# Shared expert's first products beside the ranking, one-hot rows in quarters, residual added by VectorE between tiles

**Profile.** The page is one execution under the profiler, slowest core; times in us unless marked ns, Lnnn a source line. Parts: engine busy times, 40 slices in busy tenths (PEclk is TensorE's granted clock), DMA queues, the critical chain, the costliest instruction groups (busy, mean ns, idle before and its releaser), DMA issues.

```text
span 2010.0 us, 46957 instructions
## 1 busy us (share of the span) xinstructions
PE 1719.2 (86%) x14448; PEld 1259.3 (63%) x14448; DVE 1841.2 (92%) x3060; ACT 1581.0 (79%) x4185; POOL 1581.1 (79%) x1294
## 2 busy tenths in 40 slices
PE   5888888888898999887988999887989998887984
PEld 3556656655666666665666666665666666655884
DVE  4899999997999999988899999998999999996565
ACT  5888888878888888868788888868888888853453
POOL 1898999985788888875788888875888888873674
PEclk8999999989999999989899999989999999998998
DMA  2000000000000000000000000000000000023013
GB/s 54 1 1 0 0 0 0 0 0 1 1 0 0 0 0 0 0 1 1 1 0 0 0 0 0 0 1 1 2 0 0 0 0 0 0 75 110 27 51 95
DMA packets 25810, 21.25 MB, mean 11 GB/s; under 512 B 6166, under 2 KB 22316, under 8 KB 25740
## 3 DMA queue, kind: packets, MB, share of 16 engines
q1 hardware_dynamic: 22988, 14.74, 2.5%
q0 software_dynamic: 2752, 5.64, 1.0%
HBM read 15.46 MB, written 4.92 MB: 10 GB/s over the span
## 4 chain that ended last, share of the span: by engine, by line
PE 34%; DVE 14%; ACT 11%; POOL 9%; issue 8%; DVEq 1%; DMA 1%; POOLq 0%; ACTq 0%; SPq 0%
PE ups L1448 13%; DVE hring L955 7%; POOL gring L399 6%; PE yps L1425 6%; PE mm L1388 4%; ACT U L487 3%; ACT nrm L563 2%; ACT decay L545 2%; PE mm L1380 2%; DVE hring L965 2%; POOL y_rows L448 1%; PE ups L1454 1%; POOL U L441 1%; DVE xD L849 1%; PE mm L1405 1%
## 5 line engine op out<-in xcount | busy, mean ns | idle before, releaser
L399 POOL TENSOR_TENSOR gring<-hring,crep 128x1024 f32<-128x1024 f32 x576 | 1363.7, 2367 | 235.8 <-DVE hring L965 149.2
L487 ACT ACTIVATE U<-v,Bn 128x256 f32<-128x256 f32 x2176 | 896.6, 499 | 0.0
L955 DVE TENSOR_TENSOR_SCAN hring<-decay,hcar,ups 128x512 f32<-128x512 f32 x663 | 794.0, 1261 | 15.5 <-PE ups L1448 15.5
L1448 PE MATMUL ups<-ident,U 128*128 128x128 f32 x4608 | 733.0, 285 | 17.9 <-ACT U L487 6.3
L1448 PEld LDWEIGHTS ups<-ident,U 128*128 128x128 f32 x4608 | 555.3, 151 | 229.4 <-issue 152.4
L965 DVE TENSOR_TENSOR_SCAN hring<-decay,hcar,ups 128x256 f32<-128x256 f32 x978 | 663.8, 729 | 32.8 <-PE ups L1448 16.6
L1425 PE MATMUL yps<-gring,sel 128*32 128x256 f32 x4608 | 373.6, 397 | 116.9 <-POOL gring L399 114.5
L1425 PEld LDWEIGHTS yps<-gring,sel 128*32 128x32 f32 x4608 | 91.6, 109 | 220.0 <-POOL gring L399 175.9
L1388 PE MATMUL mm<-imix,yT 128*128 128x256 f32 x544 | 129.0, 380 | 0.0
L1454 PEld LDWEIGHTS ups<-ident,hcaT 72*128 72x128 f32 x816 | 125.9, 195 | 0.0
L1454 PE MATMUL ups<-ident,hcaT 72*128 (+1 forms) x816 | 116.2, 212 | 0.0
(11 more groups left out here) (252 smaller groups left out, 2117.9 us busy)
## 6 DMA issues: line engine op xcount, KB each, us to landing
decay<-in_We SPq DMA_DIRECT2D x12, 384.0 KB, 6.8
decay<-in_We SPq DMA_DIRECT2D x12, 192.0 KB, 6.6
gring<-y_rows SPq DMA_DIRECT2D x8, 256.0 KB, 4.6
xmid<-in_hidden SPq DMA_DIRECT2D x8, 128.0 KB, 3.1
h_rows<-U SPq DMA_DIRECT2D x4, 256.0 KB, 3.5
out<-xmid SPq DMA_DIRECT2D x8, 128.0 KB, 1.9
U<-h_rows,nx POOLq DMA_INDIRECT x43, 2.8
y_rows<-U,nx POOLq DMA_INDIRECT x43, 2.3
```

What stands on the lines that cost most here:

```text
L399: nc.gpsimd.tensor_tensor(gring[:, g % 4, :, :], hring[:, g % 4, :, :], crep[:, b, q:q + 1, :].to_broadcast([128, 4, T]), ALU.mult).then_i ...
L487: last = A(U[:, q, tt, :, 32 * n:32 * n + 32], v[:, b, tt, :].rearrange("p (k d) -> p k d", k=8), ACT.Copy, scale=Bn[:, b, tt, 4 * q + n:4 ...
L955: V.tensor_tensor_scan(hring[:, g % 4, 2 * k:2 * k + 2, :].rearrange("p j t -> p (j t)"), decay[:, tile // 2, b, :, :].rearrange("p j t -> ...
L1448: last = MM(ups[:, bank, at:at + 128], U[:, q, tt, 4 * blk + j, :], ident[:, :], start=True, stop=not state, is_transpose=True, skip_group ...
```

**Timings so far.**

| what | value |
|---|---|
| time, median of 3 runs | 2007.07 us (2006.34 to 2007.79) |
| the profiled execution's own time | 2011.77 us |
| its span | 2010.0 us |
| mean granted TensorE clock | 0.969 of full speed |
| busy: PE, DVE, ACT, POOL | 86%, 92%, 79%, 79% |
| gathers (POOL L441), 43, mean of one | 1.02 us |
| last scatter (POOL L448) starts | 1987.90 us |

**Reference program.**

```python
def ffn(x, ...):                       # x: 2 x 1024 rows of 128
    def geglu(h):
        a, g = split(h, 2, axis=-1)
        return a * gelu(g)             # exact gelu
    ys = geglu(xf @ Ws1 + bs1) @ Ws2 + bs2          # shared expert, hidden width 256
    logits = (xf @ Wr + br) / 1.5
    top_val, top_idx = top_k(logits, 2)             # 2 of 12 experts per row
    w = softmax(top_val) spread over the 12 experts
    yE = geglu(xf @ We1[e] + be1[e]) @ We2[e] + be2[e]   # hidden width 384
    yr = sum over e of w[:, e] * yE[e]
    return ys + yr
h = layernorm(x) * (1 + cb) + sb
x = x + gb * ffn(h)
```

**Patch.**

- TensorE: `shared_up(2)`, `(3)` and `(4)` now stand beside the transposes of the router weights, ahead of the one-hot products; `(5)` stands behind these, ahead of `shared_down(0)`; `(6)` and `(7)` stand ahead of `shared_down(1)`. `shared_down` runs its four bias products first.
- For the first four of the eight products, ScalarE also copies the linear half with its bias out of PSUM (Identity), and GpSimd multiplies it by the gelu; VectorE does the last four as before. `shg` has four buffers instead of two.
- VectorE builds both one-hot rows by quarters, and TensorE starts on the first quarter.
- The gated addition of the shared output to `xmid` moves from GpSimd, where it stood between the first six gathers and the tile loop, to VectorE, after tiles 6, 9, 12 and 15.

```diff
@@ -41,6 +41,7 @@
 NTL = NASG + NE - 1
 NSH = 2 * NC
 AHEAD = 6
+NSP = 4
 RING = 8
@@ -250,7 +251,8 @@
         hm = uflat[:, 0:4 * TOK].rearrange("p (x d) -> p x d", d=DM)
         xg = uflat[:, 2048:3072].rearrange("p (s d) -> p s d", d=DM)
         yr = uflat[:, 3072:4096].rearrange("p (s d) -> p s d", d=DM)
-        shg = uflat[:, 4096:6144].rearrange("p (c k t) -> p c k t", c=2, k=2)
+        shg = tuple(r.rearrange("p (k t) -> p k t", k=2) for r in
+                    (uflat[:, 4096:5120], uflat[:, 5120:6144], hflat[:, 2 * TOK:4 * TOK], hflat[:, 4 * TOK:6 * TOK]))
         ohhi = uflat[:, 6144:6144 + NASG * NTL].rearrange("p (m j) -> p m j", m=NASG)
         ohlo = gflat.rearrange("p (m j) -> p m j", m=NASG)
         y12 = gflat.rearrange("p (k x d) -> p k x d", k=2, d=DM)
@@ -434,6 +436,10 @@
                     pool.wait_ge(h_mod, c * NB + b + 1)
                     G(hm[:, x, :], hm[:, x, :], each(rows[:, 1, b, :], NT), ALU.add).then_inc(h_row, 1)
+            for n in range(NSP):
+                pool.wait_ge(s_gelu, 2 * n + 2)
+                G(shg[n // 2][:, n % 2, :], shg[n // 2][:, n % 2, :], gel[:, n % 2, :], ALU.mult).then_inc(s_act, 1)
+
             def gather(j):
                 if j >= RING:
@@ -453,15 +459,6 @@
             pool.wait_ge(r_id, 6)
             for j in range(AHEAD):
                 gather(j)
-            for c in range(NC):
-                pool.wait_ge(s_y, c + 1)
-                for b in range(NB):
-                    G(ysh[c][:, :, :].rearrange("p u (w d) -> p (u w) d", d=DM)[:, b * NT:(b + 1) * NT, :],
-                      ysh[c][:, :, :].rearrange("p u (w d) -> p (u w) d", d=DM)[:, b * NT:(b + 1) * NT, :],
-                      each(rows[:, 2, b, :], NT), ALU.mult).then_inc(s_gb, 1)
-                pool.wait_ge(s_gb, NB * c + NB)
-                G(xmid[:, c, :, :], xmid[:, c, :, :], ysh[c][:, :, :].rearrange("p u (w d) -> p (u w) d", d=DM),
-                  ALU.add).then_inc(s_base, 1)
             for j in range(NTL):
                 if j + AHEAD < NTL:
                     gather(j + AHEAD)
@@ -767,7 +764,11 @@
             def shared_gelu(n):
                 act.wait_ge(s_mm, n + 1)
+                if n >= 2:
+                    act.wait_ge(s_act, n - 1)
                 A(gel[:, n % 2, :], ups[:, 2 + n % 2, :], ACT.Gelu, bias=bs1s[:, 2 + n % 2:3 + n % 2]).then_inc(s_gelu, 1)
+                if n < NSP:
+                    A(shg[n // 2][:, n % 2, :], ups[:, n % 2, :], ACT.Identity, bias=bs1s[:, n % 2:n % 2 + 1]).then_inc(s_gelu, 1)
             def shared_y(c):
@@ -802,22 +803,27 @@
                 A(yr[:, j % RING, :], mm[:, j % 2, 0:128], ACT.Copy).then_inc(t_y, 1)
             act.wait_ge(x_in, 16 * N_X)
-            shared_gelu(0)
-            shared_gelu(1)
-            for c in range(NC):
+
+            def weights_T(c):
+
                 act.wait_ge(w_T, c + 1)
                 A(wTs[c], mm[0:NE + 1, c % 2, :], ACT.Copy).then_inc(w_Ts, 1)
+
+            for n in range(3):
+                shared_gelu(n)
+            weights_T(0)
+            weights_T(1)
+            shared_gelu(3)
+            weights_T(2)
+            weights_T(3)
+            shared_gelu(4)
             act.wait_ge(id_mm, 1)
             A(idsb, yps[0:NTL, 0, 0:128], ACT.Copy).then_inc(id_sb, 1)
-            for n in (2, 3):
-                act.wait_ge(s_act, n - 1)
-                shared_gelu(n)
+            shared_gelu(5)
             shared_y(0)
-            for n in range(4, NSH):
-                act.wait_ge(s_act, n - 1)
-                shared_gelu(n)
-                if n == 5:
-                    shared_y(1)
+            shared_gelu(6)
+            shared_gelu(7)
+            shared_y(1)
             x_tile(0)
             x_tile(1)
             shared_y(2)
@@ -1229,10 +1235,9 @@
             def shared_act(n):
-                dve.wait_ge(s_gelu, n + 1)
-                if n >= 4 and n % 2 == 0:
-                    dve.wait_ge(s_dn, n // 2 - 1)
-                V.scalar_tensor_tensor(shg[:, n // 2 % 2, n % 2, :], ups[:, n % 2, :], bs1s[:, n % 2:n % 2 + 1], gel[:, n % 2, :],
+                dve.wait_ge(s_gelu, NSP + n + 1)
+                dve.wait_ge(s_act, NSP)
+                V.scalar_tensor_tensor(shg[n // 2][:, n % 2, :], ups[:, n % 2, :], bs1s[:, n % 2:n % 2 + 1], gel[:, n % 2, :],
                                        ALU.add, ALU.mult).then_inc(s_act, 1)
             dve.wait_ge(r_e, 1)
@@ -1277,18 +1282,17 @@
             dve.wait_ge(r_pos, 11)
             V.tensor_copy(hilof, hilo.bitcast(U32)).then_inc(r_pos, 1)
             dve.wait_ge(r_pos, 12)
-            V.tensor_tensor(ohhi, number[:, 0:NTL].rearrange("p (o j) -> p o j", o=1).to_broadcast([128, NASG, NTL]),
-                            hilof[:, 0, :].rearrange("p (m o) -> p m o", o=1).to_broadcast([128, NASG, NTL]),
-                            ALU.is_equal).then_inc(r_hi, 1)
-            dve.wait_ge(r_hi, 1)
-            V.tensor_tensor(ohhi, ohhi, rowid1.rearrange("p (m o) -> p m o", o=1).to_broadcast([128, NASG, NTL]),
-                            ALU.mult).then_inc(r_hi, 1)
             for q in range(4):
                 m = slice(8 * q, 8 * q + 8)
+                V.tensor_tensor(ohhi[:, m, :], number[:, 0:NTL].rearrange("p (o j) -> p o j", o=1).to_broadcast([128, 8, NTL]),
+                                hilof[:, 0, m].rearrange("p (m o) -> p m o", o=1).to_broadcast([128, 8, NTL]),
+                                ALU.is_equal).then_inc(r_hi, 1)
                 V.tensor_tensor(ohlo[:, m, :], number.rearrange("p (o j) -> p o j", o=1).to_broadcast([128, 8, 128]),
                                 hilof[:, 1, m].rearrange("p (m o) -> p m o", o=1).to_broadcast([128, 8, 128]),
                                 ALU.is_equal).then_inc(r_lo, 1)
-
+                dve.wait_ge(r_hi, 2 * q + 1)
+                V.tensor_tensor(ohhi[:, m, :], ohhi[:, m, :], rowid1[:, m].rearrange("p (m o) -> p m o", o=1).to_broadcast([128, 8, NTL]),
+                                ALU.mult).then_inc(r_hi, 1)
             V.tensor_tensor(passed, ends.rearrange("p (o e) -> p o e", o=1).to_broadcast([128, NTL, NE]),
                             number[:, 0:NTL].rearrange("p (j o) -> p j o", o=1).to_broadcast([128, NTL, NE]), ALU.is_le).then_inc(own, 1)
@@ -1297,8 +1301,7 @@
             dve.wait_ge(own, 2)
             V.tensor_scalar(eid.bitcast(U32), eidf, NE - 1.0, None, ALU.min).then_inc(own, 1)
-            shared_act(0)
-            shared_act(1)
+            shared_act(4)
             dve.wait_ge(id_T, 1)
             V.tensor_scalar(rowu.bitcast(U32), yps[:, 1, 0:NTL], 0.25, None, ALU.add).then_inc(r_id, 1)
             dve.wait_ge(r_id, 1)
@@ -1310,8 +1313,19 @@
             dve.wait_ge(r_id, 4)
             V.tensor_scalar(hidx.bitcast(U32), tok, 0.0, None, ALU.max).then_inc(r_id, 1)
-            for n in range(2, NSH):
+            for n in range(5, NSH):
                 shared_act(n)
+
+            def base(c):
+
+                y = ysh[c].rearrange("p u (w d) -> p (u w) d", d=DM)
+                dve.wait_ge(s_y, c + 1)
+                for b in range(NB):
+                    V.tensor_tensor(y[:, b * NT:(b + 1) * NT, :], y[:, b * NT:(b + 1) * NT, :],
+                                    rows[:, 2, b, :].rearrange("p (o d) -> p o d", o=1).to_broadcast([128, NT, DM]),
+                                    ALU.mult).then_inc(s_gb, 1)
+                dve.wait_ge(s_gb, NB * c + NB)
+                V.tensor_tensor(xmid[:, c, :, :], xmid[:, c, :, :], y, ALU.add).then_inc(s_base, 1)
             def weights(j):
@@ -1338,6 +1352,8 @@
                 last.then_inc(t_act, 1)
                 if j + 2 < NTL:
                     weights(j + 2)
+                if j in (6, 9, 12, 15):
+                    base((j - 6) // 3)
             dve.wait_ge(s_base, NC)
             for c in range(NC):
@@ -1715,7 +1731,10 @@
                 c, k = n // 2, n % 2
                 if n >= 2:
-                    pe.wait_ge(s_act, n - 1)
+                    if n - 2 < NSP:
+                        pe.wait_ge(s_gelu, 2 * (n - 2) + 2)
+                    else:
+                        pe.wait_ge(s_act, n - 1)
                 MM(ups[:, k, :], ws1[:, 128 * k:128 * k + 128], hTf[:, c, :], start=True, stop=True)
                 MM(ups[:, 2 + k, :], ws1[:, HS + 128 * k:HS + 128 * k + 128], hTf[:, c, :], start=True, stop=True).then_inc(s_mm, 1)
@@ -1727,10 +1746,12 @@
                 else:
                     pe.wait_ge(s_y, c - 1)
                 for x in range(NTT):
-                    o = mm[:, c % 2, 128 * x:128 * x + 128]
+                    MM(mm[:, c % 2, 128 * x:128 * x + 128], wTs[c][:, 128 * x:128 * x + 128], be2s[:, :], start=(x == 0), stop=False,
+                       skip_group_check=True)
+                for x in range(NTT):
                     for k in range(2):
-                        MM(o, shg[:, c % 2, k, 128 * x:128 * x + 128], ws2[:, k, :], start=(k == 0), stop=False)
```

(26 more changed lines are left out.)

**Forecast.** TensorE up to the first expert tile's output, then GpSimd's gathers and scatters, were taken as the limit. Gains of 0.7, 5.4 and 2.2 us sum to 8.3, less 0.8: net 7.5 us, so 1999.6 us, between 1997.4 and 2003.2.

**Outcome.** Faster: a run takes 0.51% less time than it did.

The kernel after takes 1996.23 us (median of 5 runs, 1995.78 to 1998.6), the kernel before in the same rounds 2006.95 us (2006.34 to 2007.79). The ratio is 0.9949, with a 95% interval from 0.9934 to 0.9963: 10.7 us faster. The two profiled executions lie further apart, 2010.0 and 1996.8 us of span. Before, that is at 1830.05 us, after at 1828.02 us; from there to the end it is 179.95 and 168.78 us, 11.2 us less.

The account below looks back on a forecast made before the run.

Parts of the forecast that it names:

- the end moves with the first scatter: Tile loop: GpSimd takes about 2.6 us per tile, TensorE 2.0 us, so the first scatter's start sets the end.
- three gains: Ahead of the first scatter: one-hot start 0.7 us, three pairs of first products 5.4 us, scatter behind its output 2.2 us.
- quarters of the one-hot rows and TensorE's queue: One-hot products: quarters allow a start near 1837, but TensorE's queue is busy until about 1838.6; 0.7 us gained.
- The forecast's way to a slower kernel: Early products at half speed delay one-hot products some 5 us, unabsorbed additions cost 7 us; about 2011 us; slower: 0.03.
- Three pairs of first products out of the stretch: Behind the ranking: three of six pairs leave, each two steps of 0.86 us, somewhat more for the first; 5.4 us gained.
- The first scatter follows its output at once: First tile: GpSimd's residual addition and gather no longer precede the scatter, which follows within 0.4 us; 2.2 us gained.
- VectorE's additions between the tiles and disturbances: Tiles 6 to 15: four additions of about 1.6 us, nearly all absorbed; 0.8 us charged, including VectorE and GpSimd disturbing each other.

**Why the prediction was wrong.**

The kernel became 10.7 us faster (1996.23 us); forecast were 7.5 us (1999.6 us, range 1997.4 to 2003.2 us). The direction and the place were right, the gain was too small, and the time fell below the range. The main cause of the outcome is that GpSimd, whose gathers and scatters limit the tile loop, could issue its first scatter 12.9 us earlier, counted from the ranking's count product on TensorE (40.79 instead of 53.73 us): 10.8 us because TensorE's queue reached the first expert tile's output sooner (40.23 instead of 50.99 us), 2.2 us because the scatter then follows at once. In the profiled pair 11.2 us of it reached the end.

1. The forecast said that the end moves with the first scatter, since GpSimd's roughly 2.6 us per tile limit the loop from the first to the last scatter. Right: the loop took 105.5 to 106.6 us in all eight traces, whatever came ahead of it.

2. **The step that failed is a term missing from the sum: the new order of the shared expert's second products.** The forecast named only three gains and priced this reordering at nothing. A second product was thus taken to cost the same after as before. The new order is worth 4.5 us at the first scatter. Before, each of the four second products went eight times between matmuls over 13 rows (the biases) and over 128 rows and took 4.2 us; with the four bias matmuls first it takes 3.06 us. With only the old order put back, the first scatter came 4.5 us later than in the kernel after (45.29 instead of 40.79 us) and count product to end took 172.6 instead of 168.8 us. With alternation and the new accumulation flags it was as slow as with the old ones; with the bias matmul replaced by one over 128 rows in the old order, a second product took 2.68 us. Each change of row count costs 0.19 us by this: eight changes explain the 4.2 us, two the 3.06 us. The chain of work before showed it: a piece of two bias matmuls cost 0.41 us, and one of four others 0.64 us, so two cost more than half of four.

3. The forecast had quarters of the one-hot rows and TensorE's queue together bring 0.7 us. They brought 1.0 us (the one-hot products end 18.29 instead of 19.32 us behind the count product), but that the two figures are close is luck: two steps that the forecast did not have cancel. By the forecast the one-hot products start when TensorE's queue is free, 8.55 us behind the count product, and run as long as before. The queue was free at 8.70 us, but they started at 10.41 us, because VectorE was late; and they ran 7.88 us instead of 10.06 us.

   The quarters alone brought 4.4 us in the kernel that left the first products behind: 2.2 us of earlier start, and 2.2 us because TensorE, idle for 2.56 us instead of 4.75 us, kept 2.4 GHz and ran the 64 products in 7.88 us. The products moved ahead gave 3.3 us of that back, and not through TensorE's queue, as the forecast had it: GpSimd's gating products made three steps of VectorE's ranking (one operation, a pair, one operation) 1.0 to 1.1 us longer each. With those GpSimd products cut to 4 columns the three steps were as short as before and the one-hot products started 2.3 us earlier; the queue was then the limit. The Trainium skill, page "GPSIMD Engine Reference", section 1, has GpSimd share its SBUF interfaces with VectorE, with contention for VectorE's operations with two SBUF inputs; the three delayed steps are of that kind, and the traces agree. The forecast's way to a slower kernel, early products at half speed, did not come: from 1827 to 1846 us the granted clock was whole.

4. Three pairs of first products out of the stretch: 5.4 us forecast, 5.2 us measured. Together with point 3, moving them netted only 1.8 us.

5. The first scatter follows its output at once, because GpSimd no longer adds to the residual: 2.2 us forecast and 2.2 us measured (2.74 to 0.56 us; the forecast had the scatter follow within 0.4 us, which would be 2.3 us). With the additions put back on GpSimd alone, the distance was 2.91 us.

6. For VectorE's additions between the tiles and disturbances 0.8 us were charged. The loop of after was 0.8 us longer than that of before, but the agreement is luck: the two loops ran level up to the 25th scatter, long after the last addition, and the loss came behind it. Five other traces with the same additions had 105.6 to 106.0 us against 105.5 us with them on GpSimd; by these the additions cost 0.1 to 0.5 us. The contention that did cost time lay in the ranking (point 3), and a further 1.0 us, not in the forecast, went behind the last scatter; its cause is open.

The four gains at the first scatter add up: quarters 4.4, products moved 1.8, second products 4.5, additions 2.2 us, together the 12.9 us; less 0.8 us in the loop and 1.0 us behind it, the profiled pair differs by 11.2 us. Without the 4.5 us the gains would have been 8.4 us, near the forecast's 8.3 us, in part by the luck in point 3.

**To carry to other kernels.**

- Price every reordering of matmuls, not only what is moved between engines: short products over few rows, put between products over all rows, cost 0.19 us at each change here, and grouping them gave 4.5 us for no work saved.
- A wait of TensorE is worth more than its length where it drops the clock: here, cutting a wait from 4.75 to 2.56 us gave 2.2 us of waiting and 2.2 us of speed.
- Work moved onto GpSimd beside VectorE's critical operations is not free; look at which of VectorE's operations run in the same microseconds. Here three steps with two inputs in SBUF grew by 1.0 to 1.1 us each beside GpSimd products of about 1.3 us.

**What the runs showed of the hardware.**

- A float32 product over 13 rows and 128 columns between products over 128 rows took 0.41 us for its two passes; one over 128 rows in the same place took 0.22 us. Grouped, eight passes over 13 rows took 1.08 us.
- A VectorE operation of 128x12 elements took 1.18 us instead of 0.17 us while a GpSimd product of 128x512 ran, so it was held to the end of the products: it began at 1830.10 us and ended at 1831.28 us, the GpSimd pair at 1831.25 us. A reduction of 128x192 elements inside the first of these GpSimd products kept its 0.35 us, and an operation of 128x192 elements with one input in PSUM its 0.36 us.
